# A four-layer graph network: every engine's program written out, and layer 0's self product split in two parts per operand

## What was changed

Loops are gone from every program: each engine's instructions for each tile are written out, with constants in place of registers. In layer 0's node stage ScalarE copies the landed turned tile into a high part, GpSimd subtracts it for the low part, and TensorE runs twelve fp32r matmuls on them in place of four fp32 ones. Both parts have four slots. The other steps of that stage move two tiles back, the store one. The whole weight is no longer kept; it is split in the first block beside the other one.

```diff
-def in_steps(eng, n, stages, unrolled=False):
-    deepest = max(lag for lag, _ in stages)
-    first = -(-(deepest + UNROLL) // UNROLL)
-    last = n // UNROLL
...
-    straight(range(first * UNROLL))
-    with eng.Fori(first, last) as i:
-        for j in range(UNROLL):
-            for lag, stage in stages:
-                stage(Tile(i, j - lag))
-    straight(range(last * UNROLL, n + deepest))
+def in_steps(n, stages):
+    order = []
+    for k, (lag, _) in enumerate(stages):
+        for t in range(n):
+            when = lag(t) if callable(lag) else t + lag
+            if when is not None:
+                order.append((when, k, t))
+    for _, k, t in sorted(order):
+        stages[k][1](Tile(t))
...
-            first_weights = WeightSplit(ph, [(w_neigh0, 0)])
+            first_weights = WeightSplit(ph, [(w_neigh0, 0), (w_self0, 1)])
...
-                sp.dma_start(w_self_whole[:], w_self0.rearrange("(c p) n -> p c n", p=P)).then_inc(whole_weight_in, 16)
...
             if inner:
                 xt = sb("xt", [P, UNROLL, DC, P], F32, ph)
-            else:
-                hi = sb(f"x_hi{layer}", [P, 2, DC, P], F32R, ph)
-                lo = sb(f"x_lo{layer}", [P, 2, DC, P], F32R, ph)
+            PARTS = UNROLL if inner else 2
+            hi = sb(f"x_hi{layer}", [P, PARTS, DC, P], F32R, ph)
+            lo = sb(f"x_lo{layer}", [P, PARTS, DC, P], F32R, ph)
...
             def load(sp, t):
                 if inner:
                     if t.has(UNROLL):
-                        sp.wait_ge(node_product_done.sem, node_product_done.upto(t, UNROLL))
+                        sp.wait_ge(node_low_done.sem, node_low_done.upto(t, UNROLL))
...
-                in_steps(sp, NT, [(0, load_next), (3, load_weights), (7, store)])
+                in_steps(NT, [(0, load_next), (3, load_weights), (8 if inner else 7, store)])
...
+                def low(t):
+                    pool.wait_ge(node_high_done.sem, node_high_done.upto(t))
+                    if t.has(PARTS):
+                        pool.wait_ge(node_product_done.sem, node_product_done.upto(t, PARTS))
+                    nc.gpsimd.tensor_tensor(lo[:, t.slot], xt[:, t.slot], hi[:, t.slot].bitcast(F32),
+                                            ALU.subtract).then_inc(node_low_done.sem, 1)
+
                 if inner:
-                    in_steps(pool, NT, [(0, fetch), (1, add_beta)], unrolled=True)
+                    in_steps(NT, [(1, fetch), (0, low), (3, add_beta)])
...
                 def high(t):
-                    act.wait_ge(node_turned.sem, node_turned.upto(t))
-                    if t.has(2):
-                        act.wait_ge(node_product_done.sem, node_product_done.upto(t, 2))
-                    nc.scalar.activation(hi[:, t.half], turned_bank[t.half][:], ACT.Copy)\
-                        .then_inc(node_high_done.sem, 1)
+                    if inner:
+                        act.wait_ge(xt_landed.sem(t), xt_landed.landed(t))
+                    else:
+                        act.wait_ge(node_turned.sem, node_turned.upto(t))
+                    if t.has(PARTS):
+                        act.wait_ge(node_product_done.sem, node_product_done.upto(t, PARTS))
+                    nc.scalar.activation(hi[:, t.offset % PARTS], xt[:, t.slot] if inner else turned_bank[t.half][:],
+                                         ACT.Copy).then_inc(node_high_done.sem, 1)
                 if inner:
-                    stages = [(4, norm2("apply", act)), (1, norm1("squares", act)), (2, norm2("squares", act)),
-                              (1, norm1("std", act)), (2, norm2("std", act))]
+                    stages = [(0, high), (6, norm2("apply", act)), (3, norm1("squares", act)), (4, norm2("squares", act)),
+                              (3, norm1("std", act)), (4, norm2("std", act))]
...
                 if inner:
-                    stages = [(1, preact), (2, norm1("rstd", dve)), (1, residual), (2, center), (1, norm1("mean", dve)),
-                              (2, outer), (3, norm2("rstd", dve)), (3, norm2("shift", dve))]
+                    stages = [(3, preact), (4, norm1("rstd", dve)), (3, residual), (4, center), (3, norm1("mean", dve)),
+                              (4, outer), (5, norm2("rstd", dve)), (5, norm2("shift", dve))]
...
-                def whole_product(t):
-                    pe.wait_ge(xt_landed.sem(t), xt_landed.landed(t))
+                def split_from_load(t):
+                    pe.wait_ge(node_low_done.sem, node_low_done.upto(t))
                     if t.has(UNROLL):
                         pe.wait_ge(y2_done.sem, y2_done.upto(t, UNROLL))
-                    for c in range(DC):
-                        last = nc.tensor.matmul(bank(t), xt[:, t.slot, c, :], w_self_whole[:, c, :],
-                                                start=c == 0, stop=c == DC - 1)
-                    last.then_inc(node_product_done.sem, 1)
+                    split_product(bank(t), hi[:, t.slot], lo[:, t.slot], slot).then_inc(node_product_done.sem, 1)
```

More of the change, by code:

```diff
@@ L18, with __init__ @@
 class Tile:
-    def __init__(self, loop, offset):
-        self.loop, self.offset = loop, offset
+    def __init__(self, offset):
+        self.offset = offset
         self.slot = offset % UNROLL
@@ L26, in times @@
     def times(self, size, add=0):
[L28 to L35, removed]
+        return self.offset * size + add
     def has(self, back):
-        return not isinstance(self.loop, int) or self.offset >= back
+        return self.offset >= back
 class Count:
@@ L71, in landed @@
     def landed(self, tile, back=0):
-        return tile.turn(16, len(self.sems)) + (self.bases[self.place(tile)] - 16 * back)
+        return self.bases[self.place(tile)] + 16 * (tile.offset // len(self.sems) + 1 - back)
     def used(self, n):
@@ L80, in close @@
         self.bases = [v for _, v in self.used(n)]
-def in_steps(eng, n, stages, unrolled=False):
-    deepest = max(lag for lag, _ in stages)
-    first = -(-(deepest + UNROLL) // UNROLL)
-    last = n // UNROLL
-    def straight(steps):
-        for s in steps:
-            for lag, stage in stages:
[L93 to L98, removed]
-    straight(range(first * UNROLL))
-    with eng.Fori(first, last) as i:
-        for j in range(UNROLL):
-            for lag, stage in stages:
-                stage(Tile(i, j - lag))
-    straight(range(last * UNROLL, n + deepest))
+def in_steps(n, stages):
[7 more added lines that the diff above has]
+        stages[k][1](Tile(t))
 def build(nc, x, x_turned, src, dst, edge_weight, w_self0, b_self0, w_neigh0, b_neigh0, gamma, beta,
@@ L167, in build @@
         w_lo = [sb(f"w_lo{k}", [P, DC, D], F32R) for k in range(3)]
-        first_layer = ctx.enter_context(ExitStack())
-        w_self_whole = sb("w_self_whole", [P, DC, D], F32, first_layer)
         pool_steps = sem("pool_steps")
         rows_in = sem("rows_in")
-        whole_weight_in = sem("whole_weight_in")
         weight_landed = sem("weight_landed")
@@ L220, in stage @@
                 def stage(t):
-                    if isinstance(t.loop, int) and t.offset < DC * len(self.jobs):
+                    if t.offset < DC * len(self.jobs):
                         chunk(eng, t.offset)
@@ L353, in scatter_records @@
                         rec[:, t.offset, :], None).then_inc(scattered.sem(t), 16)
-                in_steps(pool, ET, [(0, scatter_records)], unrolled=True)
+                in_steps(ET, [(0, scatter_records)])
             @block.scalar
@@ L371, in copy_hot @@
                     nc.scalar.activation(hot_hi_t[:, t.half, :], p_hot[t.half][:], ACT.Copy).then_inc(hot_copied.sem, 1)
-                in_steps(act, ET, [(0, copy_hot)])
+                in_steps(ET, [(0, copy_hot)])
             @block.vector
@@ L474, in _ @@
                 dve.wait_ge(src_all_done, 1)
-                in_steps(dve, ET, [(0, make_table), (3, sum_rank), (2, rank)])
+                in_steps(ET, [(0, make_table), (3, sum_rank), (2, rank)])
                 dve.wait_ge(nodes_mm, 1)
@@ L532, in look @@
                                      start=True, stop=True).then_inc(looked.sem, 1)
-                in_steps(pe, ET, [(0, turn), (1, look)])
+                in_steps(ET, [(0, turn), (1, look)])
                 pe.wait_ge(last_pos_done, 1)
@@ L712, in load_weights @@
                 def load_weights(t):
-                    if isinstance(t.loop, int) and t.offset == 0:
+                    if t.offset == 0:
                         weights.load(sp)
@@ L718, in prefetch @@
                 def prefetch(t):
-                    if isinstance(t.loop, int) and t.offset == 0:
+                    if t.offset == 0:
                         load_first(sp)
                 if to_nodes:
-                    load_weights(Tile(0, 0))
+                    load_weights(Tile(0))
                 else:
-                    in_steps(sp, ET, [(0, store), (0, load_weights), (8, prefetch)])
```

(88 more changed lines are left out.)

## What the kernel has to compute

```python
# layer 0, then x = layernorm(x + layer0(x))
msg = h[dst] @ W_neigh.T + b_neigh
neigh = segment_sum(msg, src) / maximum(deg, 1)[:, None]
out = relu(h @ W_self.T + b_self + neigh)
x = h + out
layer0 = (x - mean) * rsqrt(var + 1e-5) * gamma + beta
...
# layer 1: relu(x @ self_w.T + self_b + agg @ neigh_w.T + neigh_b)
# layer 2: segment_sum(x[dst] * edge_weight, src) @ weight.T
# layer 3: attention over the edges, 8 heads
```

## Where the time went without the edit

| | before |
|---|---|
| time, median of 3 runs | 1640.92 us (1640.46 to 1645.88) |
| profiled execution: time | 1634.73 us |
| its span | 1632.6 us |
| TensorE busy | 1409.1 us (86%) |
| VectorE busy | 1211.5 us (74%) |
| ScalarE busy | 884.7 us (54%) |
| GpSimd busy | 785.7 us (48%) |
| DMA, mean over the span | 204 GB/s |

### One profiled run, no edit

One profiled execution on the slowest core, in us unless ns is written; L12 is line 12 of the kernel. 1 busy time (PEld: TensorE's weight loads), 2 busy tenths in 40 slices (PEclk: granted clock), 3 DMA queues, 4 the chain that ended last, 5 costly groups with the idle time before them and its releaser, 6 DMA issues. The chain is left out here.

```text
span 1632.6 us, 25640 instructions
## 1 busy us (share of the span) xinstructions
PE 1409.1 (86%) x6032; PEld 1019.2 (62%) x6032; DVE 1211.5 (74%) x3291; ACT 884.7 (54%) x1983; POOL 785.7 (48%) x765
## 2 busy tenths in 40 slices
PE   1749999999998699999999949885889999999961
PEld 1338883444443588777777737663777788888850
DVE  8969877999999788676666648775357777776773
ACT  2212216777777221287777747776345655555543
POOL 2743216666664332254554546776223445454535
PEclk9869999999999799999999979998899999999985
DMA  3037538989996555498999965654989933333312
GB/s 116 2 108 255 162 126 261 292 297 300 298 302 235 181 189 165 150 300 300 311 298 304 312 222 162 181 179 165 348 275 293 312 112 107 99 107 95 106 62 86
DMA packets 155002, 333.50 MB, mean 204 GB/s; under 512 B 21409, under 2 KB 26569, under 8 KB 154677
## 3 DMA queue, kind: packets, MB, share of 16 engines
q1 hardware_dynamic: 112212, 201.74, 35.8%
q0 software_dynamic: 42720, 130.99, 26.7%
HBM read 213.59 MB, written 123.98 MB: 207 GB/s over the span
## 5 line engine op out<-in xcount | busy, mean ns | idle before, releaser
L1105 PE MATMUL pp_n<-w_self_whole,xt 128*128 128x512 f32 x632 | 276.9, 597 | 3.6 <-DVE y_outer L1063 3.5
L1105 PEld LDWEIGHTS pp_n<-w_self_whole,xt 128*128 128x128 f32 x632 | 116.1, 190 | 163.8 <-issue 129.4
L662 PE MATMUL pp_e<-w_hi,edge_hi 128*128 128x512 f32 x480 | 199.7, 416 | 0.1
L642 POOL DMA_INDIRECT g<-neigh_rows,node_idx x158 | 153.3, 970 | 91.6 <-DMA neigh_rows<-rows 52.2
L757 ACT ACTIVATE edge_hi<-sums 128x512 fp32r<-128x512 f32 x120 | 75.3, 628 | 221.6 <-DVE sums L790 218.7
L662 PE MATMUL pp_e<-w_hi,edge_lo 128*128 128x512 f32 x480 | 189.8, 396 | 0.0
L662 PE MATMUL pp_e<-w_lo,edge_hi 128*128 128x512 f32 x480 | 188.9, 393 | 0.0
L790 DVE TENSOR_TENSOR_SCAN sums<-same_run,sums,pt_e 128x128 f32<-128x128 f32 (+1 forms) x468 | 185.6, 458 | 1.8 <-issue 0.2
L1035 DVE TENSOR_TENSOR pp_n<-pp_n,g 128x512 f32<-128x512 f32 x158 | 110.3, 698 | 61.1 <-PE pp_n L662 42.6
L1341 POOL TENSOR_TENSOR ev_lo<-ev,ev_hi 128x512 fp32r<-128x512 f32 x40 | 51.6, 1290 | 213.2 <-ACT ev_hi L1403 213.2
L842 PE MATMUL pt_e<-ident,e 128*128 128x128 f32 x480 | 78.7, 291 | 69.0 <-ACT e L750 37.4
(11 more groups left out here) (214 smaller groups left out, 3670.3 us busy)
## 6 DMA issues: line engine op xcount, KB each, us to landing
values<-done SPq DMA_DIRECT2D x234, 256.0 KB, 5.2
neigh_rows<-rows SPq DMA_DIRECT2D x80, 256.0 KB, 2.0
xt<-in_x_turned SPq DMA_DIRECT2D x79, 256.0 KB, 5.3
x<-in_x SPq DMA_DIRECT2D x78, 256.0 KB, 5.2
x<-values SPq DMA_DIRECT2D x78, 256.0 KB, 4.3
pair<-values SPq DMA_DIRECT2D x39, 512.0 KB, 5.8
out_x<-pair SPq DMA_DIRECT2D x39, 512.0 KB, 6.7
w_stage<-in_L_gnn_W SPq DMA_DIRECT2D x3, 1024.0 KB, 5.5
```

The costliest lines, as they stand in the source:

```text
L642: nc.gpsimd.indirect_dma_start(to[:, landed.place(t), :], None, x_dram, bass.IndirectOffsetOnAxis(ap=indices[:, t.offset:t.offset + 1], ax ...
L662: last = nc.tensor.matmul(bank, a[:, c, :], w[slot][:, c, w_cols], start=(c == 0 and a is hi and w is w_hi), stop=(c == DC - 1 and a is lo))
L1105: last = nc.tensor.matmul(bank(t), xt[:, t.slot, c, :], w_self_whole[:, c, :], start=c == 0, stop=c == DC - 1)
```

## On the chip

New time over old: 1.0446, so slower.

| | before | after |
|---|---|---|
| time, median of 4 runs | 1640.69 us (1640.29 to 1645.88) | 1714.53 us (1711.15 to 1720.06) |
| profiled execution: time, span | 1634.73, 1632.6 us | 1715.64, 1713.8 us |
| TensorE busy | 1409.1 us (86%) | 1390.2 us (81%) |
| VectorE busy | 1211.5 us (74%) | 1205.0 us (70%) |
| ScalarE busy | 884.7 us (54%) | 918.7 us (54%) |

The changed kernel is slower: the ratio after to before is 1.0446, 95% interval 1.0411 to 1.0481.

What follows compares the result with a forecast made beforehand. The prediction took a ring of waits through GpSimd's addition, SyncE's loads and the landing to bound layer 0's node stage: 69 us more, less 4 us for writing out, on 1640.69 us before, gives 1705 us, range 1650 to 1765 us.

Steps and rivals of the forecast that it cites:

- a ring of waits: Layer 0's node stage: GpSimd's late beta addition delays SyncE's load of x and the next turned tile, costing 69 us more.
- GpSimd as the wall behind the ring: Layer 0's node stage: gather issue, addition and subtraction make a GpSimd step of 3.56 us, at best 10 us more.
- the forecast's pace for the kernel before: Layer 0's node stage before the change: TensorE's fp32 matmuls take 3.43 us per tile, 271 us for 79 tiles.
- The ring's length: Layer 0's node stage: two steps last at least 3.56 + 1.2 + landing + 0.63 us, estimated at 4.3 us per tile.
- 3.2 us for the landing: Layer 0's node stage: turned tile's landing estimated at 3.2 us at a slower stage's lower traffic, against today's 5.3 us.
- The gap between the issues of rows and turned tile: SyncE's queue in layer 0's node stage: turned x is issued 1.2 us after the load, behind it and a store.
- writing the programs out saves little: All programs: TensorE already without gaps in layer 0's node stage, edge stages otherwise untouched; 4 us taken off.
- The weight split in the preparation: Preparation: second weight split adds four copies and four subtractions where VectorE waits for memory anyway, counted as nothing.

## Looking back

### Why the prediction was right, and which of its terms were wrong

The forecast was 1705 us, slower, with a range of 1650 to 1765 us; the kernel took 1714.53 us.

**The main cause was right.** The forecast named a ring of waits, and a ring is what made the kernel slower. In layer 0's node stage SyncE may load a tile's rows of x only after GpSimd has added beta four tiles back, and the next turned tile is issued behind that load. It then has to land, be copied by ScalarE and be subtracted by GpSimd, and only then comes the addition that releases the next load but one. The change closed this ring by moving the addition from one step late to three and by putting the subtraction ahead of it. The stage became 89.5 us longer (364.2 in place of 274.7 us), and the ring is 76 to 78 us of that. With the turned tile issued two tiles ahead the stage took 286.1 us and the kernel 1634.38 us; with beta added one step sooner and nothing else altered, 287.9 us and 1634.72 us, where the changed kernel took 1714.53 us. In both, GpSimd then goes from one operation to the next almost without a pause.

**GpSimd as the wall behind the ring fits the trace, and was a little undersized.** The forecast added an addition of 1.30 us, a subtraction of 1.29 us and a gather issue of 0.97 us to 3.56 us per tile, 10 us more than before. With the ring cut, GpSimd's subtractions stood 3.68 us apart, mostly since there is 0.16 us before the gather, and the stage took 286.1 - 274.7 = 11.4 us more than before. That 10 and 11.4 lie so close is in part luck: the forecast's pace for the kernel before was also too fast, 3.43 us per tile read from one window, where the stage took 3.52.

**The ring's length came out of two errors of opposite sign.** The forecast counted GpSimd's whole step of 3.56 us in it. But GpSimd's order is gather, subtraction, addition, and between the landing and the end of the releasing addition lie only the last two, 2.53 us in the trace: 1.0 us too much. The forecast also took 3.2 us for the landing, in place of 5.3 us before, since a slower stage moves less; no row gave the 3.2. The traffic did fall, from 298 to some 220 GB/s, but the turned tile still landed in 5.3 us. In the changed kernel's trace SyncE releases the rows of x, a store and the turned tile within a microsecond, and it is the rows, issued first, whose landing fell from 5.2 to 3.2 us. The turned tile, issued last of the three, gained nothing. In the four other kernels tried, at 285 to 310 GB/s and with the turned tile again the last of the three, the rows landed in 4.4 to 4.9 us and the turned tile in 5.3 to 5.7. That queueing behind the other two is the reason is an inference from these medians; it wasn't tried by itself. The gap between the issues of rows and turned tile was 0.96 us, not 1.2. In sum, from the end of one addition to the end of the next but one: 0.08 us to the issue, 0.96 to the turned tile's, 4.74 until ScalarE's copy starts, 0.71 until the subtraction starts, and 2.53, which is 9.02 us for one pair of tiles in the trace. The pair beside it took 9.55 us and the mean is 9.34, where the forecast had 8.6. So the ring came out nearer than its terms: over the stage 20 us short (69 forecast, 89.5 measured).

The Trainium skill, in SBUF — State Buffer (The DMA setup-cost knee), gives a fit of about 2 us plus the bytes at 436 GB/s, and warns that it is an approximation. For 256 KB that is an estimate of 2.6 us; the trace has 5.3 us as the median of this transfer, and the measurement decides. With 2.6 us in place of 5.3 the ring would have taken an estimated (9.34 - 2.7) / 2 = 3.3 us per tile, less than GpSimd's 3.68, and would not have been seen.

**The step that failed: "writing the programs out saves little".** The forecast took off 4 us, because TensorE showed no gaps in layer 0's stage and the edge stages were held to be untouched. Writing out the kernel before, with nothing else, took it from 1637.97 to 1614.83 us, 23 us; the two traces, whose spans differ by 16.1 us, show 12.8 us of it in layer 1's node stage and 6.2 us in layer 0's, and nothing in the edge stages. In layer 0 the missing gaps misled: TensorE counts as busy for the whole of 200 us before and after the writing out, with 458 matmuls and then 468. The kernel before has 24.9 us of waits for VectorE's last addition at TensorE's weight loads there, and the written-out one has none. Layer 1's node stage the forecast never looked at for this: TensorE was busy for 168.28 of 180 us there and waited for the loads of x. Writing out SyncE's programs alone brought that stage from 267.9 to 253.2 us and the kernel to 1622.09 us. In the changed kernel this gain, 13.5 us, covered part of the ring's loss. Luck has a share in the total, then: the ring was forecast 20 us short, the writing out some 10 us short in the other direction, and the two partly cancel.

**The weight split in the preparation** was counted as nothing, and is small. VectorE's last addition for the first tile of layer 0 starts 2.9 us later in the changed kernel; the kernel before, only written out, has 2.2 us of this as well (258.7 against 256.5 us). With the ring cut it starts at 260.5 and 261.7 us, where the changed kernel has 259.4. So some 1 to 3 us are left for the split and for the late start of the low parts, and these three, whose preparation is the same, differ by 2.3 us among themselves.

**Splitting the product took one wall away and built a higher one.** The 3.52 us per tile of before, with TensorE's fp32 matmuls, went; GpSimd, which had a gather issue and an addition, got the subtraction as well, and its 3.68 us took their place. With the ring cut the split version needs 1634.38 us, while the whole fp32 product, equally written out, needs 1614.83 us.

### What to carry to other kernels

When steps are given to other engines, follow the release of every load through the issuing engine's program order. Here a transfer also waited for the semaphores of the transfers ahead of it, and a lag of one step decided whether two or three tiles shared 9.3 us. Take the landing from a row of a transfer at the same place in its burst, not from the mean traffic: here the last of three stayed at 5.3 us while the traffic fell by a quarter. When no engine and no DMA share is full in a stage, look for such a ring; moving one issue or one lag tests it in one run. And a TensorE that counts as fully busy may still be held back: look at what its weight loads wait for.

### What the runs showed that was not expected

Writing out only SyncE's loops, which hold no computation, made the kernel 0.8% faster (ratio 0.992). In layer 1's node stage the DMA rate rose from 302 to 322 GB/s in the window from 720 to 900 us. And the landing of a 256 KB load did not fall with the traffic: at 216 to 226 GB/s the median was still 5.3 us for the last of three issues, while that of the first was 3.2 us.
